# Group norm variances gathered over 128 partitions and 128 columns, a shared zero buffer, and a new instruction sequence for layer 1

### What is the reference?

```python
def _L0_attn_ref(hidden_states, ...):          # B, T, NH, DV = 4, 1024, 4, 32
    ...
    o = _rwkv6_scan(r_, k_, v_, w_, bonus)
    o = o.transpose(0, 2, 1, 3)
    mean = o.mean(-1, keepdims=True)
    var = o.var(-1, keepdims=True)
    o = (o - mean) * jax.lax.rsqrt(var + EPS)
    o = o.reshape(x.shape[0], x.shape[1], VD) * gn_weight + gn_bias
    o = o * jax.nn.silu(g)
    return o @ W_o.T

def reference(...):
    xn = _layernorm(x, axis=-1)
    x = x + _L0_attn_ref(xn, ...) + _L0_ffn_ref(xn, ...)     # layer 1
    xn = _layernorm(x, axis=-1)
    x = x + _L1_attn_ref(xn, ...) + _L1_ffn_ref(xn, ...)     # layer 2
    return x
```

### What was edited?

Group norm: the variances of a turn lie on 128 partitions by 128 columns. Each of the four groups of 32 partitions (q) holds half a tile: its 256 tokens are two pieces of 128 columns, which go to different rows of the group by two shifted views of one matrix and add up in PSUM. So the gathering has eight matmuls of 128 columns in place of two of 512, and the spreading eight of 128 in place of two of 512; in the spreading the second half of a tile waits for a semaphore of the first. The root and the reciprocal act on 128 x 128, not 64 x 512. The buffer of zeros is now a part of the experts' sum buffer (comb), whose first write waits until the zeros have been stored to DRAM. The matmuls of `busy` have 256 columns, not 384, and the last fold has four of them, not three. The matrix that folds the experts is made of 48 columns instead of 64. The letters of layer 1's order come from another search; layer 2's stay.

```diff
-            self.nc.tensor.matmul(bank[:, 0:3 * P], w("mean128"), w("mean128", 0, 3 * P), start=True, stop=True)
+            self.nc.tensor.matmul(bank[:, 0:2 * P], w("mean128"), w("mean128", 0, 2 * P), start=True, stop=True)
...
-                self.k.busy(banks.bank("fold", p), self.w, 3)
+                self.k.busy(banks.bank("fold", p), self.w, 4)
...
                 if i:
                     v.wait_ge(*banks.full("out", i - 1))
+                else:
+                    v.wait_ge(self.blanked, 16 * GROUPS)
                 V.tensor_copy(self.comb[:, :], banks.bank("fold", p)).then_inc(*banks.empties("fold", p))
...
-            for s in range(2):
-                e.wait_ge(self.squared, 2 * (it - 1) + s + 1)
-                p = E.matmul(banks.bank("gv", it)[32 * s:32 * s + 32, :], gather, self.square(s), start=True, stop=True)
+            e.wait_ge(self.squared, 2 * it)
+            for m in range(2):
+                for q in range(4):
+                    p = E.matmul(banks.bank("gv", it)[32 * q:32 * q + 32, 0:CH], w("groups", 4 - 4 * m, 36 - 4 * m), self.square(q // 2)[:, self.piece(q, m)], start=m == 0, stop=m == 1)
             p.then_inc(banks.filled, 1)
             for s in range(2):
                 yield FIRST["gs", it, s]
                 e.wait_ge(*banks.free("gs", it, s))
                 e.wait_ge(self.inverted, it)
-                E.matmul(banks.bank("gs", it, s), w("spread")[32 * s:32 * s + 32, :], self.kct[32 * s:32 * s + 32, :], start=True, stop=True).then_inc(banks.filled, 1)
+                for q in (2 * s, 2 * s + 1):
+                    if q % 2:
+                        e.wait_ge(self.half_spread, 2 * (it - 1) + s + 1)
+                    rows = slice(32 * q, 32 * q + 32)
+                    for m in range(2):
+                        p = E.matmul(banks.bank("gs", it, s)[:, self.piece(q, m)], w("spread", m * P, m * P + P)[rows, :], self.kct[rows, 0:CH], start=True, stop=True)
+                    p.then_inc(banks.filled if q % 2 else self.half_spread, 1)
...
-            A.activation(self.kct[0:64, :], banks.bank("gv", it)[0:64, :], ACT.Sqrt, bias=self.eps[0:64]).then_inc(*banks.empties("gv", it))
+            A.activation(self.kct[:, 0:CH], banks.bank("gv", it)[:, 0:CH], ACT.Sqrt, bias=self.eps).then_inc(*banks.empties("gv", it))
...
+    def piece(self, q, m):
+
+        first = (q % 2) * 2 * CH + m * CH
+        return slice(first, first + CH)
...
-            V.reciprocal(self.kct[0:64, :], self.kct[0:64, :]).then_inc(self.inverted, 1)
+            V.reciprocal(self.kct[:, 0:CH], self.kct[:, 0:CH]).then_inc(self.inverted, 1)
...
 FIRST_ORDERS = {
     "PE":
-        "affaffghghahigcccigbacckccjcgcddcjjccddccjcdcckdddckccaccecdccddcckcdcckdcbcdcckaccddcckcddccaeddlccelckkccddcclclcclddffccbffccagddcchmcmhc"
...
+        "aaffffgahghhiccgcccibgacckcjcgdddccjcdcjccddcckcdccdcjcckdccdekaccddcckcbcdccddccdckccakccddeccddclaecclkkccddcclcllcffddccmffcabcgcddecchhc"
...
-            zeros = k.sb("zeros", [P, HID], ctx=c0)
+            comb = k.sb("m0_comb", [P, TILE], ctx=c0)
+            zeros = comb[:, 0:HID]
...
-             ("spread", (part[:, None] % 32 == 8 * (part // 32)).astype(f32)),
...
+             ("groups", pad(np.kron(np.eye(4, dtype=f32), np.concatenate([np.zeros((32, 4), f32), np.full((32, 4), 1 / 32, f32)], axis=1)), 36)),
+             ("spread", (part[:, None] % 32 == (4 * np.arange(2)[:, None] + 8 * (part // 32)).reshape(-1)).astype(f32)),
```

More of the change, by code:

```diff
@@ L437, with __init__ @@
     TERM_SLOTS, SHARE_SLOTS, ACT_SLOTS = 6, 3, 8
-    def __init__(self, k, c, w, w1s, stack, shares, x, prep, banks):
+    def __init__(self, k, c, w, w1s, stack, shares, x, prep, banks, comb):
         self.k, self.w, self.w1s, self.stack, self.shares, self.x, self.prep, self.banks = k, w, w1s, stack, shares, x, prep, banks
@@ L446, in __init__ @@
         self.both = [sb(f"both{n}", [P, TILE]) for n in range(4)]
-        self.comb = sb("comb", [P, TILE])
+        self.comb = comb
         self.terms_landed = [k.sem(f"m0_terms_landed{n}") for n in range(self.TERM_SLOTS)]
@@ L504, in tensor_fold @@
             if p == FOLDS - 1:
-                self.k.busy(banks.bank("fold", p), self.w, 3)
+                self.k.busy(banks.bank("fold", p), self.w, 4)
             e.wait_ge(self.folded, 4 * p + 4)
             for q in range(4):
-                last = E.matmul(banks.bank("fold", p)[32 * q:32 * q + 32, :], self.w("gather", 32 * (p % 2), 32 * (p % 2) + 32), self.both[q][:, :], start=True, stop=True)
+                last = E.matmul(banks.bank("fold", p)[32 * q:32 * q + 32, :], self.w("gather", 16 - 16 * (p % 2), 48 - 16 * (p % 2)), self.both[q][:, :], start=True, stop=True)
             last.then_inc(banks.filled, 1)
@@ L624, in __init__ @@
         self.mixed0 = self.add[:, :, :].rearrange("p c d -> p (c d)")
+        self.half_spread = k.sem("rw_half_spread")
         self.zeroed, self.delta_made, self.mixed0_made, self.mix_made = k.sem("rw_zeroed"), k.sem("rw_delta_made"), k.sem("rw_mixed0_made"), k.sem("rw_mix_made")
@@ L831, in tensor_out @@
         E, e, w, banks = self.k.nc.tensor, self.k.pe, self.w, self.banks
-        gather = w("mean32").rearrange("p (n f) -> p n f", f=4)[:, :, 0]
         for it in range(1, TURNS + 1):
@@ L2177 @@
     "PE":
-        "affaffghghahigcccigbacckccjcgcddcjjccddccjcdcckdddckccaccecdccddcckcdcckdcbcdcckaccddcckcddccaeddlccelckkccddcclclcclddffccbffccagddcchmcmhc"
-        "cghemddcicgcdcdmmiccgddacjcgccdeccejcdddmcacmcncnjcckddcjcbadcdckkccedccdckccdcdcckcdccdckccdcdcckcdcdceccdkclcddcclkeccldddllcffmccffabccgd"
-        "eccdcmchcddcchgccdchicgmdddcaicbcmmgddeccajccemcddgknccmjcncjcajccddcckcdccodckdkcoccodeodoccocdcockccddccdcocdcckcdedckccdeclcdccdlcckkcddd"
-        "cffcbafcfcoglccllchcddeghcmcmchiddcgcddcciccmdccdgccbddeccmmjecmcddccgcmcncnckddcdjcjcdcckcdccedccdcdcckcdccjcddccdckccdcdccecdccdckccdcdccd"
@@ L2182 @@
-        "ckccddcckklceldecckddcclcllccmmcdmdddmmemme",
+        "aaffffgahghhiccgcccibgacckcjcgdddccjcdcjccddcckcdccdcjcckdccdekaccddcckcbcdccddccdckccakccddeccddclaecclkkccddcclcllcffddccmffcabcgcddecchhc"
+        "cghccddimgccddccimddccgmmejcajccddgcmcedccjmccddnccnkccbacdddcjckccadcckdeccdkdcckccdccdckccdcdcckdccedcdclcdcckckccldddecclcdllfccfmmcbaffc"
+        "cddegccddcchhcghccdmcicgdddcammiegcceacbjccmmccdddccnngdcckcjjccddcacjcddcockcoddockccocecoddcokcckoccddcckcddccockccddeccdclcdclcceddcckkdd"
@@ L2183 @@
+        "cobafcfclcffcllgcmcdedchchcgchddccimgccddccicbcddmccgcdccdemmddcecmcmcncjcncgcdddckcjcdccdcdecckcdccjdcckcdccdjccddcckcdccdceccddcckcdccdckc"
+        "cdcdccelcclddecckcddckklccllccmmddmddmmemem",
     "ACT":
-        "aaddbddaeebeacccaffbbccccagcccecgccccecbcccccccacccccccaccbccbccacccichchecacchhhcchcccbjccdjccdddbbcccccaeecjjacjcfcccbfeccccaccjcgcgajccca"
-        "ccecckccaebbccacccccccccccccccccccchcchcchceccchhhcicbjcjddcdcdbbcccccacecjjccecccbejfcccfcjjbaccbccacgaccgcccaeecccccckccccbccccccacccccccc"
@@ L2186 @@
-        "cichccccecccchhhhhcddcbbcddccacjccjbceecccefjccjcccfcccjccbcjccgcjcccccckcccgcccecccccccccceccccccccccccccccccccccchehhhcicchchccjjccjjcjjj",
+        "aabaddddbeeeccccaffbcabcccagccccceccgcccccceccbccccacccccbccccaccbhccahccceaicchhcchcchajccjddbcdcdcbcajbccceecceccccjccffjbccjcggaccjccccec"
+        "cacccbbccacceccacckcccccccccccccchcchccceccchhcchhicccbjjccjbbcddaddccacccjeecccccjefbcacjjfcccbbcccagcaccccccgeccacecckccccccbcccccccccccch"
+        "ccccceccccahcchhhhibbcdcdcaddcjcbcccejcecceccjccccffjccbcccjccjjcccccgcckccccgccccccccecccccecccccccccccccccccccccecciccchhhchhhccjjccjjjjj",
@@ L2187 @@
     "DVE":
[L2188 to L2191, removed]
@@ L2192 @@
-        "hihhbbcbhhbhhiibbihhhihbdbhhchbhibhbjjhbbbjbjjjjlcjjd",
+        "eeeaaeaaaaffaaaffaaahaffhhhhhffaihhhfbbfahbabiaahbbahiaiabhagbhhhaiiagbbaihchhahibbihibhhhhhbhhbbiihhbhhbbbciadehhahaahhhabaaaeebaaabebaajff"
+        "bcbaaaaaffbbjaffabbaaabbjffjjhhjhhcabffahbajjhbegjdbkbkkihhhhhbbhibakgihhhihbhiibhbhhiibhhhhbiihhhbhaiibacbhabhhhacabblbaaihbbhhhhbhaadeeaaa"
+        "bjjeabaabffaacbaabaffbaaaffbbjbjajahcffdhjhhjajaajhhbbabkkfkfkbiihhhbgahhhbagbbemiihhbhmhlmibimhhhhmbbmiichiimhhbhbhhhhbbiamnihhahbhbcibaaba"
@@ L2193 @@
+        "hananbnnnnnndhnhnnhnnhhbneebaebaaaaaaaffjanbnnnnnbananncffannnbbhjfnafnbnbbbhhhbfhjcfjbjbjjhjbdjkkkkfbfbbhhhbiihhhbbchhhibhbighhbhbhibibhgbh"
+        "hhiibclbbiihhhhbbihhhhibbhhbbhhhdcibbjjbbbjbjjjchjjdj",
     "POOL":
-        "bbeeceeceeccbeeaeecddbddcccddbddbddccccddeebeebcddeeeddeecccbbddeddddddfdcdcdccfdebbedceedceeccddebeddebecddffddddddcccddbecbeeecccddeegggdd"
-        "gegggggedeedggggddgggddggddggggddddgddgggggggggdd",
+        "bbceeeecceecaebeeeddbcddcccddddbbddccccdbdbeeeeddeecddeeeedcccdbbddddddcddfdcccdfbbeedeedcceeddccebdebedecddffddddddcccbcddeebcceeddeecgggdd"
@@ L2196 @@
+        "geggggedgdgggeddggeddgggddggggddddggdgggdggggggdd",
     "SP":
```

(23 more changed lines are left out.)

### What does the profiler show before the change?

One profiled execution on the slowest core, in us unless ns is written; L12 is line 12 of the kernel. 1 busy time (PEld: TensorE's weight loads), 2 busy tenths in 40 slices (PEclk: granted clock), 3 DMA queues, 4 the chain that ended last, 5 costly groups with the idle time before them and its releaser, 6 DMA issues.

```text
span 1296.1 us, 28413 instructions
## 1 busy us (share of the span) xinstructions
PE 1192.1 (92%) x11172; PEld 595.0 (46%) x11172; DVE 1069.9 (83%) x1954; ACT 882.0 (68%) x1242; POOL 488.8 (38%) x446
## 2 busy tenths in 40 slices
PE   6889998899798999689899999999999999999977
PEld 3323433334333323255664665556566545556533
DVE  4699799979999886489988898778997888887833
ACT  3678988898688888264257576665765666666666
POOL 3544463384336653250245512555125550000242
PEclk8889999999899999789999999999999999999998
DMA  6433333232331442046664544445434443324011
GB/s 207 134 116 125 110 101 121 94 114 75 99 109 56 135 149 102 27 135 197 174 186 139 161 127 132 150 145 150 123 108 145 128 122 102 87 73 139 27 39 54
DMA packets 129876, 152.88 MB, mean 118 GB/s; under 512 B 16048, under 2 KB 90800, under 8 KB 129616
## 3 DMA queue, kind: packets, MB, share of 16 engines
q1 hardware_dynamic: 111104, 127.50, 32.5%
q0 software_dynamic: 8192, 16.79, 4.4%
q10 hardware_dynamic: 10448, 6.77, 1.7%
HBM read 109.20 MB, written 41.81 MB: 117 GB/s over the span
## 4 chain that ended last, share of the span: by engine, by line
PE 47%; DVE 12%; ACT 5%; issue 3%; DMA 1%; SPq 1%; another core or an unknown queue 1%; DVEq 0%; ACTq 0%
PE ax_sums L2901 9%; PE second_pair L2938 5%; PE second_pair L2793 5%; PE first_pair L483 3%; PE first_pair L495 3%; ACT ax_prob L2962 2%; PE second_pair L3232 2%; DVE am_top L2839 2%; PE second_bank L3216 2%; PE second_pair L3200 2%; PE second_bank L3200 2%; PE second_pair L3216 2%; PE second_bank L3232 2%; PE second_pair L2915 2%; PE second_pair L2811 1%
## 5 line engine op out<-in xcount | busy, mean ns | idle before, releaser
L2962 ACT ACTIVATE ax_prob<-second_pair 128x1024 f32<-128x1024 f32 (+1 forms) x320 | 291.8, 940 | 127.9 <-PE second_pair L2915 68.6
L529 ACT ACTIVATE m_act_h<-first_pair,const 128x1024 f32<-128x1024 f32 x256 | 274.6, 1116 | 54.3 <-PE first_pair L483 44.4
L2839 DVE TENSOR_REDUCE am_top<-second_pair 128x2 f32<-128x1024 f32 (+1 forms) x192 | 222.3, 1174 | 29.8 <-PE second_pair L2793 13.5
L3124 POOL DMA_INDIRECT m_back<-slot_results,mr_slots x128 | 124.0, 969 | 256.9 <-PE second_pair L2938 156.2
L3094 POOL DMA_INDIRECT slot_tokens<-xn,mr_slots x128 | 123.7, 966 | 238.9 <-PE second_pair L3200 103.6
L2901 PE MATMUL ax_sums<-ax_prob,al_vs 128*32 128x512 f32 (+3 forms) x1536 | 156.1, 501 | 4.1 <-ACT ax_prob L2962 3.3
L483 PE MATMUL first_pair<-m_terms,w1s 96*128 96x512 bf16 x512 | 145.7, 388 | 3.8 <-ACT m_act_h L529 2.9
L495 PE MATMUL first_pair<-m_act_h,const 128*32 128x512 f32 x1024 | 135.1, 610 | 7.5 <-DVE m_prod L544 2.7
L583 POOL TENSOR_TENSOR m_both<-m_prod,m_both 128x512 f32<-128x512 f32 x64 | 87.5, 1374 | 144.3 <-DVE m_both L544 143.3
L2938 PE MATMUL second_pair<-al_qs,al_ks 51*128 51x512 bf16 (+3 forms) x768 | 113.3, 331 | 11.2 <-ACT ax_prob L2962 6.7
L2793 PE MATMUL second_pair<-al_ks,al_qs 48*128 48x512 bf16 (+3 forms) x768 | 112.9, 328 | 9.0 <-DVE am_top L2839 3.3
(11 more groups left out here) (402 smaller groups left out, 2563.7 us busy)
## 6 DMA issues: line engine op xcount, KB each, us to landing
m_wt<-in_experts SPq DMA_DIRECT2D x96, 384.0 KB
m_share<-shares SPq DMA_DIRECT2D x128, 256.0 KB
m_rows<-slot_tokens SPq DMA_DIRECT2D x60, 128.0 KB
slot_results<-m_y SPq DMA_DIRECT2D x60, 128.0 KB
stack<-mp_part SPq DMA_DIRECT2D x48, 128.0 KB
m_terms<-stack SPq DMA_DIRECT2D x64, 96.0 KB, 3.5
qstack<-ap_qpart SPq DMA_DIRECT2D x48, 128.0 KB
al_qs<-qstack SPq DMA_DIRECT2D x32, 192.0 KB
```

The source lines that it names most:

```text
L529: A.activation(self.act_h[:, slot, :, :], banks.bank("up", n, ep)[:, :, :], ACT.Gelu, bias=self.w("b1", 4 * half + ep, 4 * half + ep + 1)) ...
L2839: V.tensor_reduce(into[:, 2 * a:2 * a + 2, at], tile[:, :, 0:n], AX, ALU.max, negate=True).then_inc(*banks.empties("max", i, m))
L2962: A.activation(dst, src, ACT.Exp, scale=SCALE).then_inc(*banks.empties("sum", i, u))
L3124: G.indirect_dma_start(self.back[q % 2][:, n, m, :], None, self.results[ph], bass.IndirectOffsetOnAxis(ap=self.route.slots[g][n][:, c * NC ...
```

### How long did it take before?

| | before |
|---|---|
| median of 3 runs | 1298.07 us (1296.13 to 1302.28) |
| the profiled execution | 1297.45 us, its span 1296.1 us |
| mean granted TensorE clock | 0.974 |
| PE busy | 1192.1 us, 92% |
| DVE busy | 1069.9 us, 83% |
| ACT busy | 882.0 us, 68% |
| POOL busy | 488.8 us, 38% |

### What did the forecast say?

Layer 1 was taken as bound by TensorE, VectorE close behind. 1298 us less 7.7 (3.2 at the end, 2.5 in the three turns before, 2 for the new sequence) gave about 1290.5 us, range 1281 to 1300.

### What happened to the run time?

New time over old: 0.9828, so faster.

| | before | after |
|---|---|---|
| median of 10 runs each | 1299.2 us (1293.02 to 1302.28) | 1274.95 us (1271.92 to 1280.74) |
| the profiled execution and its span | 1297.45 us, 1296.1 us | 1279.63 us, 1278.2 us |
| mean granted TensorE clock | 0.974 | 0.976 |
| first matmul of layer 2 | 549.21 us | 531.18 us |

The ratio is 0.9828 [0.9805, 0.9851], 1.7% faster, about 22 us; the two medians lie 24 us apart. The profiled execution of after lies near the top of its own runs, so its span shows less of it: 17.9 us, and 18.0 us of difference stand there when layer 2 begins. All of the gain lies in layer 1.

What follows compares the result with a forecast made beforehand.

Steps and rivals of the forecast that it cites:

- The new sequence: Layer 1's new instruction order: taken at 2 us less, with much uncertainty either way.
- At the end nearly all of it counts: Layer 1's end: reciprocal 2.4 us, root 0.4 us and idle matmuls 0.4 us less, about 3.2 us together.
- its 0.4 us: Last fold of layer 1: idle matmuls fall from 1152 to 1024 columns of 3.41 us, 0.4 us less.
- I take a third, 2.5 us: Three turns before the last: 8 us leave VectorE, but TensorE is longer, so 2.5 us is gained.
- On TensorE I count next to nothing: Group norm matmuls: gathering gains about half its time, spreading with its semaphore loses about as much.
- The reciprocal: Group norm on VectorE: 3334 ns for 512 columns, about 0.9 us for 128, 2.4 us less in each turn.
- the root: Group norm at layer 1's end: the root falls from 0.68 us to about 0.3 us.
- The stored zeros: Shared zero buffer: the wait for the store costs nothing, as the first sum is made long after.
- Layer 2: The second layer keeps its order and starts earlier.
- a second gap: Ahead of the last turn's means, like the 7.81 us one; middle turns give nothing: about 1303 us; slower 0.12.

Runs made afterwards that it cites:

- one letter of VectorE moved: The kernel before with VectorE's copy of the first early tile's logits moved ahead of three scale steps in layer 1's third turn; 1304.8 us, ratio 1.0055.

### Why the prediction had the direction and not the size

**The main cause.** The gain of 22 us lies in the new sequence of layer 1, and in the short reciprocal only through that sequence. The sequence alone, on the old group norm, took 13.3 us off (ratio 0.9898). The changed parts alone, on the old sequence, took nothing (1.002, interval 0.9993 to 1.0047). Together they took 22.3 us (0.9828), so the parts are worth about 9 us once the sequence is there. The largest single piece is a wait of 8.77 us ahead of the last turn's means. It came from nine scatters that GpSimd issued in one row. Moving seven of them and the one ahead of them forward, with every other engine's order as before, took the wait away and 9.7 us off the kernel (0.9925, interval 0.9894 to 0.9957). The reverse is not as plain: with the nine in one row again, the kernel after came to 0.986 (interval 0.9833 to 0.9887), too near to 0.9828 to tell. In its trace the row holds up the output matmuls by about 6 us, and the group norm behind it, free of scatters and at a higher clock, is 6.7 us shorter.

**The sequence.** "The new sequence I take at 2 us less, with much uncertainty either way": this is the term that failed, 2 us for a measured 13.3 us. In the profiles of the kernel before and of the one with the new sequence alone, layer 2 starts 13.1 us earlier: 4.0 us are won by the fourth turn's first output matmul, and 9.1 us from there to layer 2, where the wait stood. The prediction had the gap in its rows (7.81 us on TensorE). It used the gap only as the price of a second one, should the new order bring it, and not as time that the new order could take away. It called it a gap "where TensorE waited for nothing that the profile shows" and looked for no cause. The engine to look at was the one whose busy share was lowest: in the timeline of before, GpSimd's last scatter ends at 525.51 us and the copy on ScalarE starts at 526.60 us. In two other kernels with the row in the old place (the parts alone, and one letter of VectorE moved) the wait was 9.49 and 9.52 us, and ended within 2 us of the last scatter too.

**The layer's end.** "At the end nearly all of it counts", 3.2 us: on the old sequence this holds, on the new one nothing of it is left. From the gathering of the last turn to the end of the last expert fold the kernel before took 13.7 us, and with the changed parts on the old sequence it was 9.5 us, 4.2 us less, some of which a higher clock gave. With the new sequence alone, and a reciprocal of 3.33 us, it was 15.4 us, and the kernel after took 15.4 us with one of 0.94 us. What the parts won there was used up by two things that the prediction left out of its path.

The first is again the scatters. In the new sequence the last six stand in a row across this group norm, in the kernel after from 506.16 to 513.46 us. ScalarE's root then waits 2.01 us, though the gathering that it needs had ended at 512.66 us and its table was loaded at 513.17 us; VectorE's expert product starts 1.56 us after the end of the matmuls that it takes (513.52 us). In the two other kernels with these six scatters at this place (the new sequence alone, and the kernel after with the long reciprocal) the root waits 2.69 and 2.66 us; in three with none there it starts within 0.02 us of the table's load. No run moved these six alone, so what they cost the whole kernel was not measured.

The second is the clock. TensorE did nothing from 513.5 to 516.5 us, as it waited for that expert product; then its granted clock was 0.50, the level of 1.2 GHz. Windows of the kernel after at this place (length, busy us of PE, PEld, DVE, ACT and POOL, granted clock, DMA share, GB/s):

```profile
512.00:516.00 4.00, 1.50 (x24) 0.61 (x24) 0.92 (x2) 1.54 (x2) 1.16 (x2) 1.00 0.29 98
516.00:518.00 2.00, 1.46 (x8) 0.16 (x8) 1.35 (x2) 0.00 (x0) 1.26 (x1) 0.67 0.00 0
518.00:526.00 8.00, 7.84 (x32) 5.50 (x32) 2.73 (x4) 1.63 (x2) 1.26 (x1) 0.50 0.01 2
```

The sixteen records of the spreading took 3.83 us, the idle matmuls 3.78 us. With the nine scatters put back in one row, the same two groups met a granted clock of 1.00 and took 2.29 and 1.99 us. So the half clock costs 3.3 us in these two groups alone, more than the 2.4 us that the reciprocal gave. The 3.41 us of the idle matmuls before, from which the forecast took its 0.4 us, lay partly at the lower level too (mean granted clock 0.64). The Trainium skill says in "TensorE: Matmul & The Clock Gate", What's actually happening, that the throttled clock is the default and that activity releases it; the window at 0.50 behind the idle stretch agrees.

**The turns before the end.** "8 us leave VectorE, but TensorE is the longer of the two, so I take a third, 2.5 us." Three times 2.4 us is 7.2 us, not 8; and the third went wrong in both directions. On the old sequence the waits give nothing for it in these turns: there the reciprocal was laid out behind other work, and TensorE's spreading waited for it 2.3 us in the last turn alone. On the new sequence it is nearly all of it or more. There the spreading stands so close that the long reciprocal holds TensorE in all four turns, 12.9 us with the old group norm and 9.4 us with the new one (7.6 and 7.1 us of them in the first three turns), against 0.3 us with the short one; putting the long one back into the kernel after costs 17 us (0.9958 against 0.9828), a lower granted clock among it (0.967 to 0.975, against 0.975 to 0.981). A fraction of the busy time could not be right on both: what a shorter operation is worth is set by the order that is laid around it.

**Spreading against gathering.** "On TensorE I count next to nothing" was too kind. The spreading's matmuls in layer 1 went from 5.2 to 10.0 us (3.83 us of them in the last turn, at half the clock; 2.3 us in each of the others), while those of gathering, which overlap, fell from 5.0 to 2.5 us in each of the two groups. With the long reciprocal the new group norm on the new sequence came to 0.9958, and the old group norm on it to 0.9898: so the parts other than the reciprocal cost about 0.6%, and the reciprocal pays for them. Which of them costs it wasn't isolated.

**What held.** The reciprocal went as forecast from its columns: 0.95 us for 128 columns on 128 partitions, for an estimate of 0.9; the root took 0.37 us for about 0.3. The stored zeros cost nothing that the trace shows: the first sum into the shared buffer is made at 101.3 us, and VectorE doesn't wait ahead of it. Layer 2 takes the same time, and starts 18 us earlier. The forecast way to a slower kernel, a second gap, didn't come; the first one went.

**What stays open.** What in the new sequence brings the earlier turns closer (the 4.0 us won up to the fourth turn's outputs) wasn't isolated, nor why the changed parts, which shorten the end on the old sequence, gain nothing there in all: the execution that was profiled had lost 11 us ahead of it, part of it in a longer stretch at the lower clock. How a row of scatters holds up the others isn't shown either. What comes late is the start of the next instruction and not the matmul: in the wait of before, TensorE's matmul of the first means ended at 519.44 us, and VectorE, which needs its result, went on at 527.41 us. Across the row the profile names no releaser for TensorE ("issue") or calls it "remote" for ScalarE and VectorE. The list of DMA packets shows no load of instructions inside the wait of before: one lies before 511 us, the next after 531 us. The Trainium skill says in "Perfetto Trace Analysis", DMA Instruction — SWDGE (GPSIMD), that the record of such a transfer ends when its descriptors are written and not when the data has moved. The trace agrees: behind the end of the last scatter's record at 525.51 us the queue still moves 32 packets, up to 526.43 us, and ScalarE goes on at 526.60 us. In the two other kernels with this row ScalarE goes on 0.92 us after the last packet. So the wait ends soon after the scatters' traffic, but what it waits for in it was not tested.

### What carries over to other kernels?

A gap on the longest engine whose releaser the profile cannot name is worth a look at every other engine in the same microseconds, idle ones too: here it lined up with a row of nine scatters, and moving seven of them and the one ahead was worth 0.75% with nothing else touched. Then see what stands where the row goes: six scatters across the group norm held up its root by 2 us. Price a shorter operation by the waits for it in the order that will run, not in the old one: its list of waiters showed 2.3 us before, and 12.9 us once the order was drawn tighter. Price parts and order together when both change: here they gave nothing and 13 us apart, and 22 us together.

### What was unexpected of the hardware?

- Nine indirect DMAs issued back to back by GpSimd (11.1 us) held up instructions of TensorE, ScalarE and VectorE that don't use their data: ScalarE for 8.8 to 9.5 us in three kernels. With the row in another place, 64 matmuls took 8.6 us in place of 2.6; with six in a row, ScalarE waited 2.0 to 2.7 us in three kernels.
- The granted clock can stay at the lower level while TensorE is busy for most of the time: with one copy moved, it was 0.50 from 355.1 to 379.0 us, and in a window of 24 us around this TensorE was busy for 20.76 us, with no idle stretch over 1.3 us. With the changed parts on the old sequence it was 0.50 for 23.9 us at the same place in the turn (21.18 us busy), in the kernel before for 10.2 us.
- The spread between runs goes with that clock: the runs of after from 1271.9 to 1275.4 us had a mean of 0.976 to 0.981, those from 1276.2 to 1280.8 us 0.975 to 0.976.
- The reciprocal's time goes by its columns and not by its partitions: 3334 ns for 64 x 512, 3348 ns for 128 x 512, 947 ns for 128 x 128.
- VectorE's scale steps, 0.48 us in the median of 96, took 1.15 us each (four in 4.59 us, at 334 us in before) while GpSimd worked on whole tiles.
